# Edge sort of a graph network: second layer one group late in single tiles, first layer in four products of 256 edges

### What is the reference?

```python
def _mlp2(x, W1, b1, W2, b2):
    return jax.nn.silu(x @ W1 + b1) @ W2 + b2
w_ij = _mlp2(edge_feats, W_rad1, b_rad1, W_rad2, b_rad2)        # edge_feats [200000, 8]
w_ij = w_ij + _mlp2(chi_scalar, W_sph1, b_sph1, W_sph2, b_sph2) # chi_scalar [200000, 16], hidden 64
...
alpha = (q_i * w_ij * k_j).sum(axis=-1) / jnp.sqrt(jnp.float32(HD))
alpha = alpha * cutoffs[:, None]
```

### What does the change do?

The first layer becomes four products of 256 edges, one behind each even count tile, none ahead of tile 0. The second layer of group g-1 is computed during group g, one tile of edges behind each count tile. DVE's bias and weight steps for group g-1 (`products`) therefore move into its pass over group g, and they give `rows_ready`, so POOL writes group g-1 from then on. The waits on buffers follow: `group_hots` waits for `counted` instead of `mixed`, and the weight is read from the `rows` buffer instead of `grp`.

```diff
-                        if j in (1, 3):
+                        if j % 2 == 1:
                             h = j // 2
-                            act.wait_ge(hidden_ps, 2 * n + (h + 1))
+                            act.wait_ge(hidden_ps, 4 * n + (h + 1))
...
-                            act.activation(hidden[u][:, h * H * ST:(h + 1) * H * ST], ps_h[h][:, 0:H * ST],
+                            act.activation(hidden[u][:, 2 * h * ST:(2 * h + 2) * ST], ps_h[h % 2][:, 0:2 * ST],
                                            ACT.Silu, bias=b1[:, 0:1]).then_inc(silu, 1)
...
                     def hidden_layer(h):
-                        if first != 0:
-                            pe.wait_ge(silu, 2 * n + (h - 1))
-                        nc.tensor.matmul(ps_h[h][:, 0:H * ST], w1[:], attrs[u][:, h * H * ST:(h + 1) * H * ST],
+                        if first != 0 or h >= 2:
+                            pe.wait_ge(silu, 4 * n + (h - 1))
+                        nc.tensor.matmul(ps_h[h % 2][:, 0:2 * ST], w1[:], attrs[u][:, 2 * h * ST:(2 * h + 2) * ST],
                                          start=True, stop=True).then_inc(hidden_ps, 1)
-                    hidden_layer(0)
                     pe.wait_ge(hots, n + 1)
...
-                        if j == 0:
-                            hidden_layer(1)
+                        if j % 2 == 0:
+                            hidden_layer(j // 2)
                         if j == 1 and first != 0:
                             prefixes(n)
-                        if j == H:
-                            pe.wait_ge(silu, 2 * n + 2)
-                        if j >= H:
-                            for t in (2 * (j - H), 2 * (j - H) + 1):
-                                last = nc.tensor.matmul(ps_m[u][0:ST, t * D:(t + 1) * D],
-                                                        hidden[u][:, t * ST:(t + 1) * ST], w2[:], start=True,
-                                                        stop=True, skip_group_check=True)
-                    last.then_inc(mixed, 1)
+                        if first != 0:
+                            mix(n - 1, 1 - u, first, j)
+
+                def mix(m, u, first, t):
+
+                    if t == 0:
+                        pe.wait_ge(silu, 4 * m + 4)
+                        if first is None:
+                            pe.wait_ge(rows_ready, m - 1)
+                    last = nc.tensor.matmul(ps_m[u][0:ST, t * D:(t + 1) * D], hidden[u][:, t * ST:(t + 1) * ST], w2[:],
+                                            start=True, stop=True, skip_group_check=True)
+                    if t == G - 1:
+                        last.then_inc(mixed, 1)
...
+                def products(m, u):
+
+                    dve.wait_ge(mixed, m + 1)
+                    dve.tensor_tensor(biased[:], ps_m[u][0:ST, :].rearrange("p (g d) -> p g d", g=G),
+                                      b2[:, 2:3, :].to_broadcast([ST, G, D]), ALU.add).then_inc(bias_added, 1)
+                    dve.wait_ge(bias_added, m + 1)
+                    dve.tensor_tensor(rows[u][:, :, 0:D], biased[:], rows[u][:, :, W:W + 1].to_broadcast([ST, G, D]),
+                                      ALU.mult).then_inc(rows_ready, 1)
...
-                    dve.wait_ge(mixed, g + 1)
+                    if not isinstance(g, int) or g >= 1:
+                        products(g - 1, 1 - u)
                     dve.wait_ge(stored[u], 16 * G * it)
-                    nxt(dve.tensor_tensor(biased[:], ps_m[u][0:ST, :].rearrange("p (g d) -> p g d", g=G),
-                                          b2[:, 2:3, :].to_broadcast([ST, G, D]), ALU.add))
-                    dve.tensor_tensor(rows[u][:, :, 0:D], biased[:], grp[u][:, :, 2:3].to_broadcast([ST, G, D]), ALU.mult)
-                    dve.tensor_copy(rows[u][:, :, D:ROW], grp[u][:, :, 0:6])
+                    nxt(dve.tensor_copy(rows[u][:, :, D:ROW], grp[u][:, :, 0:6]))
...
-                    dve.tensor_tensor(row_at[u][:], spill_row[:], slot_row[:], ALU.add).then_inc(rows_ready, 1)
+                    dve.tensor_tensor(row_at[u][:], spill_row[:], slot_row[:], ALU.add)
```

More of the change, by code:

```diff
@@ L292, in sort_edges @@
         const_in, made = sem("const_in"), sem("made")
+        grp_made, bias_added = sem("grp_made"), sem("bias_added")
         loaded = [sem(f"loaded{u}") for u in two]
@@ L331, in _ @@
                         sp.sem_inc(taken, 1)
-                        sp.wait_ge(hidden_ps, 4 * it + (2 * u + 2))
+                        sp.wait_ge(hidden_ps, 8 * it + (4 * u + 4))
                         sp.sem_inc(taken, 1)
@@ L448, in _ @@
                 prefixes(NG)
+                for t in range(G):
+                    mix(NG - 1, (NG - 1) % 2, None, t)
             @blk.vector
@@ L455, in _, with link, group_hots @@
                 dve.tensor_copy(before[:], tri[:])
-                def group_hots(g, it, u, first):
-                    g_is_0 = isinstance(g, int) and g == 0
+                def link(ins, value):
+                    ins.then_inc(step, 1)
+                    dve.wait_ge(step, value)
+                STEPS = 11
+                def group_hots(g, it, u):
                     dve.wait_ge(loaded[u], 64 * it + 64)
[L460 to L463, removed]
+                    if not isinstance(g, int) or g >= 2:
+                        dve.wait_ge(counted, g * G - G)
+                    dve.tensor_copy(grp[u][:, :, 0:8], tbl[:, bass.ds(g * G, G), :]).then_inc(grp_made, 1)
+                    dve.wait_ge(grp_made, g + 1)
                     dve.scalar_tensor_tensor(grp[u][:, :, 8], grp[u][:, :, 6], float(NB), grp[u][:, :, 7],
@@ L472, in group_hots, with places @@
                                       ALU.is_equal).then_inc(hots, 1)
[L474 to L483, removed]
+                def products(m, u):
[5 more added lines that the diff above has]
+                                      ALU.mult).then_inc(rows_ready, 1)
+                def places(g, it, u):
+                    at = STEPS * g
                     k = [0]
@@ L517, in places @@
                     nxt(dve.tensor_tensor(spill_row[:], spill_row[:], spills[:], ALU.mult))
-                    dve.tensor_tensor(row_at[u][:], spill_row[:], slot_row[:], ALU.add).then_inc(rows_ready, 1)
[L519 to L523, removed]
-                with dve.Fori(1, NG // 2) as it:
[L525 to L529, removed]
+                    dve.tensor_tensor(row_at[u][:], spill_row[:], slot_row[:], ALU.add)
+                    assert k[0] == STEPS
+                group_hots(0, 0, 0)
+                group_hots(1, 0, 1)
+                places(0, 0, 0)
+                with dve.Fori(1, NG // 2) as it:
+                    group_hots(2 * it, it, 0)
+                    places(2 * it - 1, it - 1, 1)
+                    group_hots(2 * it + 1, it, 1)
+                    places(2 * it, it, 0)
+                places(NG - 1, NG // 2 - 1, 1)
+                products(NG - 1, 1)
                 at = STEPS * NG
```

### What did one profiled run look like?

One profiled execution on the slowest core, in us unless ns is written; L12 is line 12 of the kernel. 1 busy time (PEld: TensorE's weight loads), 2 busy tenths in 40 slices (PEclk: granted clock), 3 DMA queues, 4 the chain that ended last, 5 costly groups with the idle time before them and its releaser, 6 DMA issues. The chain is left out here.

```text
span 8049.3 us, 276944 instructions
## 1 busy us (share of the span) xinstructions
PE 6733.6 (84%) x98572; PEld 5724.7 (71%) x98572; DVE 5768.0 (72%) x16581; ACT 4432.3 (55%) x13728; POOL 2473.7 (31%) x2927
## 2 busy tenths in 40 slices
PE   2687777877888779999999489899798799998888
PEld 1344444444444449999999489789798799998788
DVE  4466565666666559989899679889799677776456
ACT  0122111211122129999999489799798466666555
POOL 0455555555656655545455200000000000000000
PEclk9999999999999999999999799999999899999889
DMA  9422222222222227777777588888897566766555
GB/s 389 159 53 55 52 52 56 53 53 54 56 53 56 56 71 233 232 225 234 221 232 230 172 301 329 287 319 325 276 339 273 175 203 200 198 198 171 155 148 164
DMA packets 629316, 1430.33 MB, mean 178 GB/s; under 512 B 248491, under 2 KB 281074, under 8 KB 625202
## 3 DMA queue, kind: packets, MB, share of 16 engines
q1 hardware_dynamic: 542629, 1234.12, 48.6%
q0 software_dynamic: 71904, 92.78, 4.0%
q10 hardware_dynamic: 14232, 96.26, 3.2%
HBM read 989.29 MB, written 436.68 MB: 177 GB/s over the span
## 5 line engine op out<-in xcount | busy, mean ns | idle before, releaser
L358 POOL DMA_INDIRECT sorted_rows<-sort_rows,sort_row_at x1568 | 1592.7, 1016 | 1207.9 <-issue 627.9
L389 ACT ACTIVATE sort_count<-sort_ps_c 50x50 bf16<-50x50 f32 x1568 | 324.9, 207 | 2202.1 <-PE sort_ps_c L421 1030.6
L1619 ACT ACTIVATE smooth_msg<-smooth_ps_a,smooth_w_rows 128x64 f32<-128x64 f32 x6000 | 1360.7, 531 | 166.3 <-PE smooth_ps_a L1716 154.1
L417 PEld LDWEIGHTS sort_ps_r<-sort_count,sort_hot_dt 50*128 50x128 bf16 x1568 | 157.8, 101 | 1268.3 <-issue 792.7
L1390 ACT ACTIVATE poly_cast<-poly_mat 128x1536 bf16<-128x1536 uint8 x500 | 714.1, 1475 | 439.5 <-PE poly_ps L1411 366.6
L431 PE MATMUL sort_ps_m<-sort_w,sort_hidden 128*128 128x64 f32 x3136 | 876.5, 435 | 0.0
L410 PE MATMUL sort_ps_h<-sort_attrs,sort_w 24*128 24x512 f32 x784 | 811.9, 1137 | 36.6 <-DMA sort_attrs<-in_attr_t 36.6
L1738 PE MATMUL smooth_ps_s<-smooth_msg,smooth_hot 128*128 128x64 bf16 x7500 | 771.5, 194 | 54.0 <-DVE smooth_last_part L1860 34.3
L417 PE MATMUL sort_ps_r<-sort_count,sort_hot_dt 50*128 50x50 bf16 x1568 | 343.1, 219 | 537.9 <-ACT sort_count L389 308.7
L1738 PE MATMUL smooth_ps_s<-smooth_last_part,smooth_hot 128*128 128x64 bf16 x7500 | 766.8, 194 | 19.3 <-issue 19.3
L1738 PE MATMUL smooth_ps_s<-smooth_rest,smooth_hot 128*128 128x64 bf16 x7500 | 766.8, 194 | 9.6 <-issue 9.6
(11 more groups left out here) (341 smaller groups left out, 16347.3 us busy)
## 6 DMA issues: line engine op xcount, KB each, us to landing
poly_mat<-counts_t SPq DMA_DIRECT2D x500, 400.0 KB
smooth_src<-src_rows SPq DMA_DIRECT2D x150, 960.0 KB
smooth_hot<-hot_rows SPq DMA_DIRECT2D x150, 960.0 KB, 7.1
smooth_src<-src_rows SPq DMA_DIRECT2D x150, 640.0 KB, 6.0
smooth_hot<-hot_rows SPq DMA_DIRECT2D x150, 640.0 KB, 7.2
graph_edges<-sorted_rows SPq DMA_DIRECT2D x125, 700.0 KB
hot_rows<-graph_hot SPq DMA_DIRECT2D x125, 640.0 KB, 3.4
src_rows<-graph_hot_t SPq DMA_DIRECT2D x125, 640.0 KB, 3.5
```

Source lines behind the costliest of these rows:

```text
L358: pool.indirect_dma_start(out=sorted_rows, out_offset=bass.IndirectOffsetOnAxis(row_at[u][:, j:j + 1], 0), in_=rows[u][:, j, :], in_offset ...
L1619: last = act.activation(at[:, i, :], ps_a[g % 2][:, i * D:(i + 1) * D], ACT.Copy, scale=w_rows[u][:, c * CHUNK + i:c * CHUNK + i + 1])
```

### How fast was the old version?

| | |
|---|---|
| median of 3 runs | 8010.99 us (8008.86 to 8043.69) |
| profiled execution | 8051.01 us, span 8049.3 us |
| busy share of the span | PE 84%, PEld 71%, DVE 72%, ACT 55%, POOL 31% |
| granted PE clock, mean | 0.968 |
| stores L358 | 1568, 1592.7 us busy |
| PE first layer L410 | 784 records, 811.9 us busy |
| PE second layer L431 | 3136 records, 876.5 us busy |

### Faster or slower?

Slower: a run takes 1.2% more time than it did.

| | before | after |
|---|---|---|
| median | 8020.22 us (8008.86 to 8054.05, 10 runs) | 8126.62 us (8103.55 to 8145.05, 10 runs) |
| span of the profiled execution | 8049.3 us | 8115.3 us |
| busy share PE, PEld, DVE, ACT, POOL | 84, 71, 72, 55, 31% | 86, 74, 71, 56, 30% |
| first and last count tile of the sort | 214.6 and 2964.4 us | 214.0 and 3004.5 us |
| start of PE's next stage | 2994.4 us | 3043.8 us |

The kernel is slower: the ratio is 1.012, with a 95% interval of 1.0101 to 1.0139, or 106 us by the medians. The forecast was 7950 us. The ten times of the kernel before lie in two clumps, six from 8009 to 8020 us and four from 8044 to 8054 us, and its profiled execution (8051 us) belongs to the upper one, so the two profiled spans lie only 66 us apart.

A forecast was written before the change was run, and what follows sets the result against it. PE, with the chain of counts through ACT, was taken to bound the sort. A shorter undisturbed group (30 us) and hidden stalls (30 us) summed to 60 us, giving 7950 us, between 7830 and 8080 us.

The forecast's parts named there:

- The bound: In the sort, PE with the chain of counts through ACT sets the pace; a group of eight takes 14.08 us.
- The first layer: On PE in the sort, four products of 256 edges cost 0.67 us a group more than two of 512.
- The second layer: On PE in the sort, four second-layer records take about 1.05 us, so one tile of edges takes 0.525 us.
- The filled waits: Three bare count tiles each get 0.5 us or more of other work, filling their wait for ACT's copy: about 0.85 us.
- The stalls: Of PE's other 2 us idle a group in the sort, longer occasional stalls, another 0.15 us is hidden, 30 us.
- The way to the other side: Stores released a group later become the sort's bound at about 14.6 us a group, near 8110 us; slower: chance 0.23.

### Why was the prediction wrong?

The change made the kernel slower by 106 us, from 8020.22 to 8126.62 us (ratio 1.012, 1.0101 to 1.0139), where 7950 us had been forecast. The main cause is that PE's float32 work costs more in single pieces than the filled waits give back. A group of eight tiles in which nothing stalls, called undisturbed here, takes 12.10 us instead of 11.80. With all stores of the sorted rows left out of both kernels, which removes nearly all the stalls of the sort, the changed kernel took 7724.19 us and the kernel before 7665.06 us, 59 us apart. That is 0.30 us times 196 groups. It is also what the two profiled executions with stores show: the undisturbed group adds 59 us, the stalls give back 20, and the sort is 41 us longer. The medians lie 47 us further apart than those without stores, and of that only about 7 us is located.

**The bound: right.** PE with the chain of counts through ACT was said to set the pace. Without stores PE is busy for 600.00 of 600 us in the changed kernel, and the kernels' times stand in the order of their undisturbed groups.

**The first layer: right in size, for the wrong reason.** Four products of 256 edges were put at 0.67 us a group more than two of 512. They cost 4 x 1.15 - 2 x 2.0 = 0.60 us. But the prediction laid a fixed 0.16 us on each float32 record. With only the split made, two products of 256 back to back in place of each one of 512, the undisturbed group stayed at 11.80 us. The fixed part is paid once per run of products with nothing between them. By the spacings, 2.0 us for 2 x 512 recorded columns and 1.15 us for 2 x 256, a column comes at 0.85 / 512 = 1.66 ns, and the fixed part is 1.15 - 0.85 = 0.30 us a run.

**The second layer: the step that failed.** The prediction took four second-layer records, two tiles of edges, at 1.05 us and put one tile at 0.525 us. That halves a pair and takes the half for the price of a single tile, so that cutting pairs into single tiles costs nothing. A single tile takes 0.62 us. Eight of them instead of four pairs cost 8 x 0.62 - 4 x 1.05 = 0.76 us a group, 149 us over 196 groups, and the prediction had 0 for it. With the tiles put back in pairs, and without stores, the group fell to 11.34 us and the kernel from 7724.19 to 7576.48 us, 148 us or 0.75 us a group. A run of 16 records (eight tiles) behind the last count tile shows the other end of the scale, here in the timeline of the changed kernel:

```profile
3007.97 3.49 PEld L436 LDWEIGHTS sort_ps_m<-sort_w,sort_hidden 128*128 128x128 f32 x16
3008.00 3.65 PE L436 MATMUL sort_ps_m<-sort_w,sort_hidden 128*128 128x64 f32 x16
```

That is 0.23 us a record or 0.46 us a tile: 0.62 alone, 0.525 in a pair, 0.46 in a long run. The Trainium skill, "TensorE: Matmul & The Clock Gate", section "Step-by-step: what each phase is for", says that the next tile's weights load while this tile's product runs, where the row groups don't conflict or the load goes to the background weight buffer. The trace agrees inside a run. It doesn't agree at the ends of runs: behind a first-layer product that signals, the next load starts with its own product, after 0.65 us of idle time on the loader.

**The filled waits: right in kind, too small.** The forecast was 0.85 us a group. The three bare tiles, which had nothing but their count products behind them, stood at 0.68 us each, of which the two count products are 0.32 us, so 3 x 0.36 = 1.08 us was to be had, and all of it went: in the undisturbed spacings of the changed kernel no wait for ACT's copy is left. The terms add up to 0.60 + 0.76 - 1.08 = 0.28 us, against the 0.30 us measured. (The forecast's own terms, 0.85 - 0.67, give a gain of 0.18 us, which it rounded down to 0.15.)

**The stalls: not settled.** The other 2 us of idle time a group were said to be partly hidden by the change, 0.15 us a group or 30 us. In the profiled executions their mean was 2.07 us before and 1.97 us after, 0.10 us less. But other single profiles differ by as much, and the medians lie 106 us apart with stores and 59 us without, measured on different chips. About 7 of these 47 us is the end of the stage, where the last group's stores come later: from the last count tile to the next stage it is 39.3 instead of 30.0 us with stores, and 20.7 instead of 18.2 us without. The other 40 us or so aren't located. The two profiles can't show them, as that of the kernel before lies 31 us above its median and that of the changed kernel 10 us below.

**The way to the other side: half right.** Later stores were named as the risk, through DVE's wait for them and at 8110 us. Making only the second layer late cost 129 us with stores (8194.41 against 8065.05 us) and 4 us without (7669.03 against 7665.06 us), at the same undisturbed group. So releasing the stores a group later does cost, and only where there are stores. DVE's wait for them is 0.8 us a group, but no wait of PE is put down to DVE between 900 and 1500 us. What grew is the time until ACT copies a count: in a disturbed stretch 5.15 us from the recorded start of the count product to the copy, 0.27 us in a quiet one. These 129 us are more than the whole change cost, so the parts don't add up: with the work also cut into single pieces the stalls fell back from 2.84 to 1.97 us a group, and with the layer late in pairs they rose to about 4 us (15.6 us a group with stores, at 11.34 us undisturbed).

What stays open is how the stores delay that handoff, why it depends on the order of PE's work, and why the split alone gained half a per cent. In the traces the stalls gather by the group's place in the loop of two groups: 3.2 us in the first and 0.9 us in the second before, 0.7 and 3.2 us in the changed kernel, 0.2 and 8.0 us with pairs. Without stores the same loops show none, so the loop's code alone doesn't make them. Whether POOL's work on the stores or their traffic does isn't parted, and leaving the loads out instead of the stores wasn't tried.

### What carries over to other kernels?

Price a piece of work by a row in which it stands as it will stand, alone between waits and signals, and not by a share of a longer run: here one float32 tile cost 0.62 us alone and 0.46 us in a run, and eight such pieces, with the first layer's four, cost 1.36 us a group where they filled 1.08 us of waits. Before filling a wait, multiply the number of new runs by the fixed part and compare. And where a loop has idle time beyond its undisturbed rhythm, take away the suspected traffic once: that shows how much of a difference is the schedule's own (here 59 us, where 106 were measured with the stores), and the fastest schedule without them can be the slowest with them (7576.48 us without, and with them a ratio of 1.041 to the kernel before).

### What did the runs show of the hardware?

- Leaving out the indirect stores of the sort, 341 transfers of 128 rows in 600 us, took 2 us of idle time a group from PE, which neither issues them nor waits for their semaphores itself: PE's time beyond the undisturbed group fell from 2.07 to 0.05 us and the kernel from 8048.34 to 7665.06 us (ratio 0.952, 0.948 to 0.9559).
- Two float32 products of 256 columns back to back took 2.0 us, as one of 512 columns did, but one of 256 between a wait and a signal took 1.15 us.
- Whether the second layer's tile stood ahead of the first layer's product or behind it made no difference (an undisturbed group of 12.10 us both ways).
- With stores, PE's count product and the ACT copy that waits for it stood up to 5.15 us apart in the stretch read, 0.27 us in a quiet one.
